# Attention on one NeuronCore: guard parts computed from a transpose of the row maxima in PSUM, with 16 instead of 12 maximum blocks run ahead

### What is the reference?

```python
h = _ada_norm(x, cond, ln1_g, ln1_b, ada1_w, ada1_b)
q, k, v = (_split_heads(h @ w + b) for w, b in ((wq, bq), (wk, bk), (wv, bv)))
q, k = _apply_rotary(q, sin, cos), _apply_rotary(k, sin, cos)
scores = jnp.einsum('bhqd,bhkd->bhqk', q, k) / np.sqrt(HD)
scores = jnp.where(attn_mask[:, None, None, :], scores, -jnp.inf)
attn = jax.nn.softmax(scores, axis=-1)
out = jnp.einsum('bhqk,bhkd->bhqd', attn, v)
x = residual + out @ wo + bo          # then norm, gelu feed-forward, residual
```

### What does the change do?

The fp32 row maxima (16 columns) are transposed, instead of the 32 fp16 columns of finished guard parts. VectorE then computes both parts from PSUM, on 16 partitions of 128 elements, straight into `guard_row`. The reduction to row maxima is alone ahead of the transpose. The run-ahead is 16 blocks, and the transpose stands four uses behind the last block; `block_max` is doubled. The guard is then use 52 of a unit, where it was use 54.

```diff
-        AHEAD = 12
-        AHEAD_OF_GUARD = 2
+        AHEAD = 16
+        AHEAD_OF_GUARD = 4
...
-        block_max = sb("block_max", [P, NR, NQ])
+        block_max = sb("block_max", [P, 2, NR, NQ])
...
-        guard = sb("guard", [P, 2, NR], F16)
-        guard_row = sb("guard_row", [2 * NR, 2, P], F16)
+        guard_row = sb("guard_row", [NR, 2, 2, P], F16)
...
-                def guard_parts(unit, base):
+                def row_maxima(unit, u, base):
 
                     dve.wait_ge(max_used, START + base + NMAX - AHEAD)
-                    steps = Steps(dve, dve_step, START + unit * MAX_STEPS)
-                    steps.then(dve.tensor_reduce(row_max[:, :], block_max[:, :, :], AX.X, ALU.max))
-                    steps.then(dve.tensor_scalar(guard[:, 0, :], row_max[:, :], -1.0 / GUARD_UNIT, None, ALU.mult))
-                    dve.scalar_tensor_tensor(out=guard[:, 1, :], in0=guard[:, 0, :], scalar=-GUARD_UNIT, in1=row_max[:, :],
-                                             op0=ALU.mult, op1=ALU.subtract).then_inc(guard_ready, 1)
+
+                    dve.wait_ge(max_scores, START + base - NUSE + GUARD_AT + 1)
+                    dve.tensor_reduce(row_max[:, :], block_max[:, (u + 1) % 2, :, :], AX.X, ALU.max).then_inc(row_max_ready, 1)
+
+                def guard_parts(unit, u, use, slot):
+
+                    dve.wait_ge(max_scores, START + use + 1)
+                    par = (u + 1) % 2
+                    dve.wait_ge(guard_stored[par], START + (unit - par) * 16)
+                    most = max_ps[0:NR, slot, 0:P]
+                    dve.tensor_scalar(guard_row[:, par, 0, :], most, -1.0 / GUARD_UNIT, None, ALU.mult).then_inc(dve_step, 1)
+                    dve.wait_ge(dve_step, START + unit + 1)
+                    dve.scalar_tensor_tensor(out=guard_row[:, par, 1, :], in0=guard_row[:, par, 0, :], scalar=-GUARD_UNIT,
+                                             in1=most, op0=ALU.mult, op1=ALU.subtract).then_inc(max_used, 1)
...
-                            dve.tensor_copy(guard_row[:, par, :], max_ps[0:2 * NR, slot, 0:P // 2].bitcast(F16))\
-                               .then_inc(max_used, 1)
+                            guard_parts(unit, u, base + p, slot)
...
                 def guard_rows(unit, slot, free):
-                    pe.wait_ge(guard_ready, START + unit + 1)
+                    pe.wait_ge(row_max_ready, START + unit + 1)
                     pe.wait_ge(max_used, START + free)
-                    pe.transpose(max_ps[0:2 * NR, slot, 0:P // 2].bitcast(F16),
-                                 guard[:, :, :].rearrange("p a r -> p (a r)"), keep["ident16"][:, :]).then_inc(max_scores, 1)
+                    pe.transpose(max_ps[0:NR, slot, 0:P], row_max[:, :], keep["ident"][:, :]).then_inc(max_scores, 1)
```

More of the change, by code:

```diff
@@ L857, in attention_stage @@
         dve_step = sem("dve_stepB", "vector")
-        guard_ready = sem("guard_ready", "vector")
+        row_max_ready = sem("row_max_ready", "vector")
         guard_stored = [sem(f"guard_stored{n}", "sync") for n in range(2)]
@@ L874, in attention_stage @@
         o_stored = [sem(f"o_stored{n}", "sync", 32) for n in range(2)]
-        MAX_STEPS = 2
         def first_use(unit):
@@ L914, in store_guard @@
                         sp.dma_start(qst[ROW_GUARD + n:ROW_GUARD + n + 1, par % NSLOT].rearrange("o h (t q) -> o (h t) q", q=P),
-                                     guard_row[n * NR:(n + 1) * NR, par % 2, :]).then_inc(guard_stored[par % 2], 16)
+                                     guard_row[:, par % 2, n, :]).then_inc(guard_stored[par % 2], 16)
                 def store_out(before, par, bg, qq):
@@ L1077, in reciprocals, with block_maximum @@
                     dve.reciprocal(inv_part[:, :], l_part[:, :]).then_inc(inv_ready, 1)
-                def block_maximum(use, slot, j):
+                def block_maximum(use, slot, par, j):
                     dve.wait_ge(max_scores, START + use + 1)
-                    dve.reduce_max(block_max[:, j // NQ, j % NQ:j % NQ + 1], max_ps[:, slot, :], AX.X).then_inc(max_used, 1)
-                def guard_parts(unit, base):
+                    dve.reduce_max(block_max[:, par, j // NQ, j % NQ:j % NQ + 1], max_ps[:, slot, :], AX.X).then_inc(max_used, 1)
+                def row_maxima(unit, u, base):
                     dve.wait_ge(max_used, START + base + NMAX - AHEAD)
-                    steps = Steps(dve, dve_step, START + unit * MAX_STEPS)
-                    steps.then(dve.tensor_reduce(row_max[:, :], block_max[:, :, :], AX.X, ALU.max))
-                    steps.then(dve.tensor_scalar(guard[:, 0, :], row_max[:, :], -1.0 / GUARD_UNIT, None, ALU.mult))
-                    dve.scalar_tensor_tensor(out=guard[:, 1, :], in0=guard[:, 0, :], scalar=-GUARD_UNIT, in1=row_max[:, :],
-                                             op0=ALU.mult, op1=ALU.subtract).then_inc(guard_ready, 1)
+                    dve.wait_ge(max_scores, START + base - NUSE + GUARD_AT + 1)
[9 more added lines that the diff above has]
+                                             in1=most, op0=ALU.mult, op1=ALU.subtract).then_inc(max_used, 1)
                 def beside(unit, u):
                     base = first_use(unit)
-                    for p, (_, j) in enumerate(USES):
+                    for p, (ahead, j) in enumerate(USES):
                         slot = (first_use(u) + p) % RING
@@ L1099, in beside @@
                         if p == NMAX - AHEAD:
-                            guard_parts(unit, base)
+                            row_maxima(unit, u, base)
                         if j < NMAX:
-                            block_maximum(base + p, slot, j)
+                            block_maximum(base + p, slot, (u + ahead) % 2, j)
                         else:
-                            dve.wait_ge(max_scores, START + base + p + 1)
-                            par = (u + 1) % 2
-                            dve.wait_ge(guard_stored[par], START + (unit - par) * 16)
-                            dve.tensor_copy(guard_row[:, par, :], max_ps[0:2 * NR, slot, 0:P // 2].bitcast(F16))\
-                               .then_inc(max_used, 1)
+                            guard_parts(unit, u, base + p, slot)
                 dve.memset(vst[:, 1, KT - LAG:, :], 1.0).then_inc(dve_consts, 1)
@@ L1114, in _ @@
                 for j in range(AHEAD):
-                    block_maximum(j, (j - NUSE) % RING, j)
+                    block_maximum(j, (j - NUSE) % RING, 0, j)
                 beside(0, -1)
```

### What does the profiler show before the change?

The page is one execution under the profiler, slowest core; times in us unless marked ns, Lnnn a source line. Parts: engine busy times, 40 slices in busy tenths (PEclk is TensorE's granted clock), DMA queues, the critical chain, the costliest instruction groups (busy, mean ns, idle before and its releaser), DMA issues. The chain is left out here.

```text
span 2984.6 us, 77120 instructions
## 1 busy us (share of the span) xinstructions
PE 2728.2 (91%) x27905; PEld 1206.5 (40%) x27905; DVE 2001.2 (67%) x3307; ACT 1672.3 (56%) x2643; POOL 1643.7 (55%) x843
## 2 busy tenths in 40 slices
PE   5777869999999999999999999999959999999999
PEld 4333323343444443434343333434324444444444
DVE  5889948887888887888878878878823322233221
ACT  2334413787887877777777877878722231133212
POOL 1657842777777777777777777777740112102210
PEclk9988977999999999999999999999979999999999
DMA  5433331002002002011020020020020111011100
GB/s 223 162 134 127 118 113 46 17 26 50 25 19 53 26 17 58 19 38 41 18 61 15 24 55 20 23 50 24 19 68 1 43 43 43 1 43 43 43 15 15
DMA packets 118694, 147.42 MB, mean 49 GB/s; under 512 B 20625, under 2 KB 85265, under 8 KB 117053
## 3 DMA queue, kind: packets, MB, share of 16 engines
q1 hardware_dynamic: 117758, 141.64, 15.6%
q10 hardware_dynamic: 580, 0.86, 0.1%
HBM read 99.43 MB, written 42.75 MB: 48 GB/s over the span
## 5 line engine op out<-in xcount | busy, mean ns | idle before, releaser
L1081 DVE TENSOR_REDUCE block_max<-max_ps 128x1 f32<-128x512 f32 x2124 | 1343.4, 684 | 277.4 <-PE max_ps L1134 274.2
L1056 ACT ACTIVATE probs<-st_ps,sc 128x512 f32<-128x512 f32 x2048 | 1273.6, 686 | 423.5 <-PE st_ps L1175 416.2
L993 POOL TENSOR_TENSOR psum<-probs 128x1024 f32<-128x1024 f32 x512 | 1206.1, 2377 | 461.3 <-PE l_ps L1201 461.3
L1134 PE MATMUL max_ps<-kst,qst 97*32 97x512 f16 x8496 | 873.8, 391 | 42.6 <-DVE block_max L1081 23.3
L1175 PE MATMUL st_ps<-qst,kst 99*32 99x512 f16 x8192 | 828.8, 382 | 7.4 <-issue 7.4
L1190 PE MATMUL o_ps<-probs,vst 128*32 128x512 f32 x4112 | 544.4, 592 | 0.9 <-issue 0.9
L1134 PEld LDWEIGHTS max_ps<-kst,qst 97*32 97x32 f16 x8496 | 249.7, 98 | 456.9 <-DVE block_max L1081 283.9
L1175 PEld LDWEIGHTS st_ps<-qst,kst 99*32 99x32 f16 x8192 | 240.6, 97 | 372.0 <-ACT probs L1056 136.7
L1370 PE MATMUL u_ps<-hC,w 128*128 128x512 f16 x1536 | 333.5, 379 | 1.3 <-POOL hC L1502 0.7
L1380 PE MATMUL y_ps<-w,gh 128*128 128x512 f16 x1536 | 334.0, 379 | 0.0
L1502 POOL TENSOR_TENSOR hC<-hfC,hC 128x512 f16<-128x512 f32 x32 | 36.0, 1156 | 477.9 <-ACT hC L1456 477.9
(11 more groups left out here) (118 smaller groups left out, 1779.6 us busy)
## 6 DMA issues: line engine op xcount, KB each, us to landing
raw<-in_L_cond_ff_w SPq DMA_DIRECT2D x16, 1024.0 KB, 5.8
kst<-k_hi SPq DMA_DIRECT2D x18, 512.0 KB
vst<-v SPq DMA_DIRECT2D x9, 1024.0 KB, 11.5
qst<-q_hi SPq DMA_DIRECT2D x68, 128.0 KB, 2.9
inv_sum<-inverses SPq DMA_DIRECT2D x132, 64.0 KB, 2.0
xs<-in_x SPq DMA_DIRECT2D x8, 1024.0 KB, 7.4
v<-vt SPq DMA_DIRECT2D x8, 1024.0 KB, 5.0
xsC<-in_x SPq DMA_DIRECT2D x8, 1024.0 KB, 8.0
```

The source lines that it names most:

```text
L993: pool.tensor_tensor(psum2[:, j % 2, heads, :], probs[:, k % NSLOT, heads, :], probs[:, (k + 1) % NSLOT, heads, :], ALU.add).then_inc(sums ...
L1056: act.activation(probs[:, kt % NSLOT, hd, :], st_ps[:, n % RING, :], ACT.Exp, scale=keep["sc"][:, C_ALPHA:C_ALPHA + 1]).then_inc(probs_rea ...
L1081: dve.reduce_max(block_max[:, j // NQ, j % NQ:j % NQ + 1], max_ps[:, slot, :], AX.X).then_inc(max_used, 1)
L1134: mm = pe.matmul(max_ps[c:c + HD, use % RING, :], qst[0:rows, u % NSLOT, hd, qt * P + c:qt * P + c + HD], kst[0:rows, u // NQ % 2, hd, kc ...
```

### What were the times without the change?

| | |
|---|---|
| time, median of 3 runs | 2995.76 us (2990.32 to 3000.13) |
| profiled execution: its own time / its span | 2986.57 us / 2984.6 us |
| busy share of the span: PE, DVE, ACT, POOL | 91%, 67%, 56%, 55% |
| mean granted TensorE clock | 0.963 |
| first and last transpose of the guard (33 in all) | 480.4 us, 2162.0 us |
| from one guard's transpose to the next but one | 1005.7 us to 1108.1 us, 102.4 us |
| L1088, shortest / median / longest | 175 / 1308 / 1347 ns |
| L1089, shortest / median / longest | 175 / 1185 / 1189 ns |

### What was expected?

TensorE was taken to bound the attention. From 2995.8 us, 67 us saved at the guards and 7.5 us added (2.5 run-ahead, 5 fp32 transpose) gave about 2937 us; the forecast was 2938 us, range 2915 to 2968 us.

### What happened to the run time?

The kernel now needs 2.4% less time.

| | before | after |
|---|---|---|
| median, us | 2993.04 (2983.06 to 3000.13, 4 runs) | 2917.43 (2916.63 to 2918.49, 4 runs) |
| ratio to before | | 0.9755, 95% interval 0.9731 to 0.9779 |
| span of the profiled execution, us | 2984.6 | 2915.8 |
| mean granted TensorE clock | 0.963 | 0.965 |
| first score matmul to last (L1175), us | 489.6 to 2169.0: 1679.4 | 494.6 to 2101.2: 1606.6 |

The kernel is 75.6 us faster (the profiled execution of before was one of its faster ones, so the spans differ by 68.8 us only). The 32 units with score work gained 1679.4 - 1606.6 = 72.8 us, 2.28 us a unit. The stretch ahead of them lost 2.5 us.

The account below looks back on a forecast made before the run.

Parts of the forecast that it names:

- TensorE bounds the stage, and its idle time is what can be won: Attention, steady stretch: TensorE is the bound, busy 473.84 of 500 us at a granted clock of 0.99.
- 2.5 us a unit of that idle time hang on the guard steps: TensorE over 31 units: 53.8 us waiting ahead of the guard's transpose plus 22.7 us for block reductions the last step delays.
- The wait ahead of the transpose goes: TensorE at the guard: the 1.74 us wait should vanish, with only the reduction of the maxima left ahead of the transpose.
- The steps cost 0.2 to 0.3 us each from PSUM: VectorE's two guard steps, 1308 and 1186 ns before, sized by a 201 ns copy out of PSUM.
- VectorE's detour: VectorE's time on the guard: to fall from about 2.9 to about 0.8 us, mostly absorbed by the ring of three slots.
- My alternative: Second guard step keeps 1.2 us, the ring runs dry about 0.5 us more a unit: 2953 us; no separate chance given.
- 2.1 us saved a unit, 67 us: TensorE's guard waiting: 2.1 us saved 32 times, 67 us, with 0.3 to 0.4 us a unit left.
- 5 us for the fp32 transpose: Guard's transpose on TensorE, 224 ns before, turns fp32: some 0.15 us more, 33 times, 5 us.
- The extra run-ahead costs 2.5 us: Stretch without score work: four more blocks, at 50 us for 80 uses, cost 2.5 us.
- the distance of four uses: Transpose four uses behind, ring of three slots: TensorE can't reach it before VectorE has passed the reduction; no separate size.
- The clock as the way to a slower kernel: TensorE without gaps granted 0.94, not 0.99, in the attention: 2.5 us more a unit, about 3005 us; chance of slower 0.03.

### Why was the prediction right, and which terms were off?

The measured time, 2917.4 us against 2993.0 before (ratio 0.9755, 0.9731 to 0.9779), was forecast as 2938 us within 2915 to 2968, so the sign and the range held; the likeliest time was 21 us too high, 18 when counted from a before of 2993.0 us. The cost of the two steps was right by luck, and the idle time at the guard was misread; both are told below.

**The main cause.** VectorE's two guard steps, a multiplication and a multiply-subtract with all operands in SBUF, couldn't end before GpSimd's running operation ended. They took 1308 and 1186 ns, and TensorE stood still meanwhile, 1.74 us a unit ahead of the guard's transpose. Reading the transposed maxima out of PSUM frees them of that: 268 and 274 ns, beside a busy GpSimd. In the kernel before, both steps ended 0.03 us after GpSimd's operation at all 32 guards that had one beside them; in the kernel after, both ended over 1 us ahead of it. Three runs carry this. Moving GpSimd's multiplication one addition earlier in the old kernel cut the second step to 175 ns and the time to 2955.4 us. Moving the steps of the old kernel, unchanged, to where GpSimd's additions end (that multiplication earlier, and 10 maximum blocks ahead instead of 12) cut both to 175 ns and the time to 2904.5 us, more than the change itself gained. And the changed kernel with its maxima copied to SBUF first had steps of 1421 and 1250 ns again and took 2978.2 us.

The Trainium skill, page SBUF — State Buffer, section "Who interferes with whom", states which operations these are: a VectorE `tensor_scalar` within SBUF can use a mode with both port pairs, one of which GpSimd shares, and any VectorE instruction with two SBUF inputs contends with a GpSimd instruction that reads SBUF; one with at most one SBUF input outside those modes doesn't, and `tensor_reduce` never does on trn2. The lengths agree with each: 1308 ns for the `tensor_scalar` and 1186 ns for the step with two SBUF inputs, then 268 ns with the only input in PSUM and 274 ns with one of two there, and 220 ns for the reduction with or without GpSimd at its side. The traces show lengths, not modes or ports.

**TensorE bounds the stage, and its idle time is what can be won: right.** It was busy 473.84 of 500 us before and is busy 493.52 after.

**2.5 us a unit of that idle time hang on the guard steps: misread.** I added 53.8 us ahead of the guard's transpose and 22.7 us ahead of maximum blocks, and put both down to the steps. Of the 22.7 us only 9.3 stood at the guards, 0.30 us each; the rest were five waits elsewhere, where VectorE itself waited for a DMA of sums, and 16.6 us of waits for maximum blocks are left after the change, none of them at a guard. So 63.1 us in 31 units, 2.04 us a unit, were shown idle at the guards.

**The wait ahead of the transpose goes: right, with the reason only half seen.** It went from 53.8 us to zero. I put it down to taking the two steps off the way to the transpose, and to the larger distance. Neither is needed. The new way of making the parts with 12 blocks ahead and the transpose two uses behind, as before, doesn't wait either and takes 2907.7 us, and with the hold gone the old order doesn't wait (2904.5 us). I had taken 1308 and 1186 ns as the steps' own lengths, though in the first unit's guard, with GpSimd idle, both took 175 ns: a minimum of 175 and a median of 1308 asked for a reason.

**The steps cost 0.2 to 0.3 us each from PSUM: the right number, by luck.** I took it from the length of a copy out of PSUM, 201 ns, and gave no reason why steps of 1.3 and 1.2 us should shrink to it. With the maxima copied from PSUM to SBUF first, at the same place in the new order, the same two steps took 1421 and 1250 ns; the source made the difference, which I hadn't seen. VectorE's detour, with the reduction, fell to 0.22 + 0.27 + 0.27 = 0.76 us against about 0.8 forecast. My alternative, in which the second step stays at 1.2 us because one operand is still in SBUF, didn't happen (274 ns).

**2.1 us saved a unit, 67 us: the term that was mis-sized.** I left 0.3 to 0.4 us a unit of waiting and charged 5 us for the fp32 transpose, so 62 us net in the units. They gained 72.8 us, 2.28 us a unit. No wait is left at the guard, the transpose grew by 53 ns (1.7 us in all), and the idle time that I summed left out what the shown end of a matmul covers. The misread 22.7 us worked the other way. At one guard TensorE took 3.49 us from the last score group ahead of it to the products behind it, and takes 1.19 us for the same steps: 2.30 us less, where the idle times shown there before sum to 2.02. My terms add up to 2936.3 us, and not to about 2937.

**The extra run-ahead costs 2.5 us: right.** The stretch without score work grew from 48.9 to 51.4 us. But the prediction counted the distance of four uses as a help, and it wasn't: the change with the old distances is 9.7 us faster (2904.4 to 2910.1 against 2916.6 to 2918.5 us). In the old kernel the new distances alone are harmful, 3097.9 us, for they put the held steps at the start of two GpSimd additions (2293 and 2262 ns).

**The clock as the way to a slower kernel: didn't happen.** The granted clock stayed at 0.99 in the steady stretch. The runs showed the opposite direction: in the old kernel with the new distances TensorE had 3.6 us of idle at a guard, and the clock fell to 0.50 shortly after. The price that I put on this path was also added up wrong: 2995.8 - 67 + 7.5 and 2.5 us for each of 32 units is 3016 us, not 3005.

**What stays open.** Within the units the larger distances cost 4.5 us of the 8.1 us between the profiled executions. The waits for maximum blocks that are left come where VectorE waits for the sums' DMA before its reciprocals (4.83 us at 718 us), once in four units after the change and mostly once in eight with the old distances: 17.8 us against 13.0 from 495 to 2100 us. Why they come more often wasn't tried. Nor was the new way of making the parts tried with 10 blocks ahead and the multiplication earlier.

### What carries over to other kernels?

When a small operation has a minimum of 175 ns and a median of 1.3 us, look at what GpSimd does in the same microsecond before reordering anything: if it ends when a GpSimd operation ends, moving either of the two by one slot may be worth as much as a rewrite. Here two constants in the old kernel (2904.5 us) did as well as the new data path (2917.4 us), but only at that phase, while with the PSUM source the two steps took 266 to 280 ns at both distances tried and beside an idle GpSimd. Time each part of a combined change by itself: one part here lost 10 us of what the other gained, and alone would have cost 105.

### What did the runs show of the hardware that I had not expected?

A VectorE step of 128 by 16 elements within SBUF took 175 ns beside an idle GpSimd and 1.2 to 2.3 us beside a busy one, by how much of GpSimd's operation was left; with 0.06 to 0.14 us left it kept its 175 ns. Two such steps in a row were held twice, each behind the next GpSimd operation. GpSimd's additions kept their length, 2.37 to 2.39 us each in the mean, in every kernel.

A TensorE that had been busy without a gap and then stood for 3.21 and 0.37 us, with little between, was granted 0.50 of its clock from about 1042 to 1045 us. So a wait of 3.6 us cost 1.7 us more after it. In the kernel before, the waits of 1.72 and 0.30 us at a guard left the clock at 1.00. The length of a wait doesn't settle it: in the kernel before a wait of 2.48 us that ended at 1329.9 us left the clock at 1.00, and in the kernel after one of 2.31 us that ended at 1299.3 us was followed by 0.50 from 1301 to 1303 us.
